# The last layer of a batch inside the next batches' feed-forward, packed triangles, and two heads' scores in row halves

**Profile.** How to read it: one execution, slowest core, us unless ns; L and a number is a source line. 1 busy time by engine, 2 the same in 40 slices (tenths; PEclk the granted TensorE clock), 3 DMA queues, 4 the chain that set the end, 5 groups by cost and what they waited for, 6 DMA issues and landing times.

```text
span 626.7 us, 7342 instructions
## 1 busy us (share of the span) xinstructions
PE 500.3 (80%) x2438; PEld 327.5 (52%) x2454; DVE 391.5 (62%) x782; ACT 223.7 (36%) x447; POOL 230.1 (37%) x162
## 2 busy tenths in 40 slices
PE   3564897997887877799898889698896797799753
PEld 2332455455455344466555556466465466468532
DVE  3956688886575778979879555435524745453443
ACT  2301461562441541212222352346645525530231
POOL 3682324223301024663656534611343234343320
PEclk9866998998998898899999979899567759755557
DMA  8888555555443000100000100000101000010010
GB/s 300 202 182 251 89 118 135 109 126 142 94 105 70 5 2 0 33 1 1 1 0 1 25 10 0 1 1 9 26 1 35 1 33 1 0 35 1 1 35 33
DMA packets 29608, 34.65 MB, mean 55 GB/s; under 512 B 11928, under 2 KB 25688, under 8 KB 27992
## 3 DMA queue, kind: packets, MB, share of 16 engines
q1 hardware_dynamic: 29552, 33.92, 21.9%
HBM read 25.32 MB, written 8.59 MB: 54 GB/s over the span
## 4 chain that ended last, share of the span: by engine, by line
PE 45%; DVE 17%; ACT 8%; POOL 6%; issue 4%; DMA 1%; DVEq 0%; ACTq 0%; POOLq 0%
PE dve_bank L1633 6%; PE dve_bank L1589 5%; PE act_bank L1644 5%; PE act_bank L1378 4%; PE act_bank L1568 3%; PE dve_bank L1568 3%; PE dve_bank L1378 3%; PE act_bank L1359 2%; POOL arena L598 2%; POOL arena L600 2%; PE act_bank L1421 2%; DVE arena L1089 2%; ACT arena L833 2%; PE dve_bank L1408 2%; PE dve_bank L1412 2%
## 5 line engine op out<-in xcount | busy, mean ns | idle before, releaser
L591 POOL TENSOR_TENSOR arena<-arena,small 128x1408 f32<-128x1408 f32 (+2 forms) x19 | 40.0, 2106 | 91.8 <-DVE small L1081 91.8
L1019 DVE TENSOR_REDUCE arena<-dve_bank 128x4 f32<-128x512 f32 x64 | 42.5, 689 | 41.9 <-PE dve_bank L1412 41.6
L690 ACT ACTIVATE arena<-act_bank 128x512 f32<-128x512 f32 (+2 forms) x72 | 34.6, 502 | 95.1 <-PE act_bank L1557 45.3
L1236 DVE SCALAR_TENSOR_TENSOR arena<-dve_bank,arena 128x512 f32<-128x512 f32 (+1 forms) x64 | 29.2, 488 | 62.5 <-PE dve_bank L1633 50.9
L1633 PE MATMUL dve_bank<-arena,ctxT 64*128 64x512 f32 (+3 forms) x128 | 58.3, 612 | 9.4 <-DVE arena L1236 9.4
L600 POOL TENSOR_TENSOR arena<-arena,small 128x1408 f32<-128x1408 f32 (+2 forms) x19 | 37.4, 1968 | 60.4 <-DVE arena L1110 40.8
L737 ACT ACTIVATE arena<-act_bank 128x512 f32<-128x512 f32 x64 | 35.4, 598 | 59.1 <-PE act_bank L1421 57.8
L1589 PE MATMUL dve_bank<-wdT,arena 128*128 128x256 f32 x192 | 50.5, 409 | 5.5 <-ACT arena L690 4.7
L1644 PE MATMUL act_bank<-arena 128*128 128x65 f32 x320 | 50.5, 330 | 0.5 <-issue 0.5
L1644 PEld LDWEIGHTS act_bank<-arena 128*128 128x128 f32 x320 | 48.9, 244 | 3.4 <-issue 3.0
L1359 PE MATMUL act_bank<-ident,arena 128*128 128x128 f32 x128 | 24.3, 352 | 32.9 <-ACT arena L833 16.2
(11 more groups left out here) (193 smaller groups left out, 984.1 us busy)
## 6 DMA issues: line engine op xcount, KB each, us to landing
k_parts<-arena SPq DMA_DIRECT2D x8, 384.0 KB, 2.6
q_parts<-arena SPq DMA_DIRECT2D x8, 384.0 KB, 3.3
arena<-k_parts SPq DMA_DIRECT2D x24, 128.0 KB, 3.8
arena<-k_parts SPq DMA_DIRECT2D x8, 384.0 KB, 5.2
arena<-q_parts SPq DMA_DIRECT2D x8, 384.0 KB, 7.3
xres<-in_x SPq DMA_DIRECT2D x4, 512.0 KB, 9.7
ctxT<-in_ctxT SPq DMA_DIRECT2D x4, 512.0 KB, 9.9
arena<-q_parts SPq DMA_DIRECT2D x8, 256.0 KB, 8.1
```

Source lines behind the costliest of these rows:

```text
L591: pool.tensor_tensor(blocks(xs), blocks(src), bc(recip, nb, BLK), ALU.mult).then_inc(q_scaled, 1)
L1019: dve.tensor_reduce(mx[:, kt, t, 4 * g:4 * g + 4], bank()[:, :].rearrange("p (h k) -> p h k", h=4), AX.X, ALU.max).then_inc(dve_read, 1)
```

**Starting point.**

- time, median of 3: 624.63 us
- profiled execution: time, span: 628.4 us, 626.7 us
- mean granted clock of TensorE: 0.838
- TensorE matmul busy: 500.3 us (80%)
- VectorE busy: 391.5 us (62%)
- ScalarE busy: 223.7 us (36%)
- GpSimd busy: 230.1 us (37%)
- chain that ended last: TensorE 45%, VectorE 17%, ScalarE 8%, GpSimd 6%

**Task.**

```python
x = x + L0_xattn(layernorm(x), ctx, ctx, mask, ...)
x = x + L0_ffn(layernorm(x), w_gate, w_up, w_down)
x = x + L1_xattn(layernorm(x), ctx, ctx, ...)
x = x + L1_ffn(layernorm(x), weight)

# L0_ffn: q() is blockwise FP4
h = silu(q(x) @ q(w_gate).T) * (q(x) @ q(w_up).T)
y = q(h) @ q(w_down).T

# L1_xattn, per head
log_D = tril(cs[:, None] - cs[None, :]) + ig            # cs = cumsum(log_sigmoid(fg))
Dm    = exp(log_D - max(log_D, axis=-1))
C     = (q @ k.T) / sqrt(64) * Dm
h     = (C / (max(|sum(C)|, exp(-max_log_D)) + 1e-6)) @ v  # then normed per head

# L1_ffn
xh = x @ hadamard;  y = quant4(xh) @ ternary(weight).T
```

**Modification.** The templates and `plan()` go; `ORDER` is one literal list. In it the second attention and the last layer of batch 0, and the second attention of batch 1, stand between the feed-forward's pairs 4 to 7; the stages of the attention are ordered anew too. The tiles of the second attention and the last layer get memory of their own (the arena grows from 31008 to 32032 words; other tiles move onto masks and weights that are no longer used), so that they may be alive with the feed-forward's. Dm and the product are kept as packed triangles of 1280 words, with a buffer for each of the four heads. The statistics of the layer norms have four slots for two. `scores` treats two heads at once, whose operands lie in partitions 0 to 63 and 64 to 127, in turn.

```diff
+NL = 4
+OFF = (0, 512, 1024, 896)
+TRI = 1280
...
-ORDER = plan()
+ORDER = [
...
+    ("gateup", (1, 0)), ("turn0", 3), ("gateup", (1, 1)), ("ln2", 2), ("xturn", 3), ("gateup", (2, 3)),
...
+    ("hturn", 3), ("gatecols", 0), ("decay", (0, 0)), ("decay", (0, 1)), ("xscale", 6), ("down", 3),
+    ("decay", (0, 2)), ("decay", (0, 3)), ("scores", (0, 0)), ("hgrid", 4), ("gather", (0, 0)),
+    ("scores", (0, 1)), ("xturn", 5), ("gather", (0, 1)), ("gather", (0, 2)), ("ln3s", 1), ("ln3a", 1),
+    ("xgrid", 6), ("xscale", 7), ("gather", (0, 3)), ("x3turn", 1), ("centre", 0), ("norm", 0), ("norm2", 0),
+    ("gateup", (5, 0)), ("gateup", (5, 2)), ("mtops", 1), ("gates", 1), ("gatelog", 1), ("gateup", (5, 3)),
+    ("gateup", (5, 1)), ("gaterows", 1), ("ln4s", 0), ("hturn", 4), ("hscale", 5), ("xturn", 6),
...
+    ("hscale", 6), ("scores", (1, 0)), ("scores", (1, 1)), ("gather", (1, 0)), ("gather", (1, 1)), ("hgrid", 6),
+    ("last", 0), ("gather", (1, 2)), ("gather", (1, 3)), ("centre", 1), ("norm", 1), ("down", 5),
+    ("gateup", (7, 0)), ("ln3s", 2), ("norm2", 1), ("gateup", (7, 1)), ("gateup", (7, 3)), ("gateup", (7, 2)),
...
+    ("hturn", 6), ("down", 6), ("gaterows", 2), ("gatelog", 2), ("spread", 1), ("hturn", 7), ("down", 7),
+    ("ln3s", 3), ("gatecols", 2), ("decay", (2, 0)), ("decay", (2, 1)), ("ln3a", 3), ("quant4", 1),
...
+    ("turnq", 3), ("last", 3),
+]
...
-        dec = [c3([TB, S]) for _ in range(2)]
-        cmat = [c4([TB, S]), c3([TB, S])]
+        dec = [c1([TRI]) for _ in range(H1)]
+        cmat = [c1([TRI]) for _ in range(H1 - 1)]
+        cmat.append(cx([TRI]))
...
# GpSimd, decay
-                dv = dec[i % 2][:, :, 0:P]
-                pool.affine_select(out=dv, in_=dv, compare_op=ALU.is_ge, fill=0.0, base=0,
-                                   pattern=[[0, TB], [1, P]], channel_multiplier=-1).then_inc(d_ready, 1)
+                three = arena[:, at:at + 3 * S].rearrange("p (t n) -> p t n", t=3)[:, :, 0:P]
+                pool.affine_select(out=three, in_=three, compare_op=ALU.is_ge, fill=0.0, base=0,
+                                   pattern=[[0, 3], [1, P]], channel_multiplier=-1)
+                fourth = dec[i % H1][:, OFF[3]:OFF[3] + P]
+                pool.affine_select(out=fourth, in_=fourth, compare_op=ALU.is_ge, fill=0.0, base=0,
+                                   pattern=[[1, P]], channel_multiplier=-1).then_inc(d_ready, 1)
...
# ScalarE, decay
-                if i >= 2:
-                    act.wait_ge(c_ready, i - 1)
-                else:
-                    act.wait_ge(hid_ready, 2 * NT)
-                    act.wait_ge(q_scaled, scaled_no["hscale", NT // 2 - 2 + i])
+                if i >= H1:
+                    act.wait_ge(c_ready, i - H1 + 1)
...
# VectorE, scores
+                b, u = bu
+                dve.wait_ge(d_ready, H1 * b + 2 * u + 2)
+                if b >= 1:
+                    dve.wait_ge(act_full, act_banks["gather", (b - 1, 2 * u + 1)])
                 for kt in range(TB):
                     m = S - kt * P
-                    dve.scalar_tensor_tensor(out=cmat[i % 2][:, kt, 0:m], in0=bank()[:, 0:m],
-                                             scalar=DH ** -0.5, in1=dec[i % 2][:, kt, 0:m],
-                                             op0=ALU.mult, op1=ALU.mult).then_inc(dve_read, 1)
+                    part = slice(OFF[kt], OFF[kt] + m)
+                    for h in (2 * u, 2 * u + 1):
+                        dve.scalar_tensor_tensor(out=cmat[h][:, part], in0=bank()[:, 0:m],
+                                                 scalar=DH ** -0.5, in1=dec[h][:, part],
+                                                 op0=ALU.mult, op1=ALU.mult).then_inc(dve_read, 1)
...
# TensorE, scores
-                part = slice(par * DH, (par + 1) * DH)
                 for kt in range(TB):
-                    pe.matmul(dve_bank()[:, 0:S - kt * P], ctxT[part, u, b * S + kt * P:b * S + (kt + 1) * P],
-                              x3T[b % 2][part, u, kt * P:S], start=True, stop=True).then_inc(dve_full, 1)
+                    for part in (slice(0, DH), slice(DH, P)):
+                        pe.matmul(dve_bank()[:, 0:S - kt * P], ctxT[part, u, b * S + kt * P:b * S + (kt + 1) * P],
+                                  x3T[b % 2][part, u, kt * P:S], start=True, stop=True).then_inc(dve_full, 1)
```

More of the change, by code:

```diff
@@ L92 @@
-BATCH = (
[6 rows of a table removed]
[L99 to L172, removed]
@@ L175 @@
-ORDER = plan()
+ORDER = [
+    ("xt", 0), ("ln1s", 0), ("ln1a", 0), ("split", 0), ("ln1s", 1), ("ln1a", 1), ("project", 0), ("project", 1),
+    ("split", 1), ("xbias", 0), ("values", 0), ("masks", 0), ("xt", 1), ("xbias", 1), ("krows", 0),
+    ("attend", -1), ("project", 2), ("masksT", 0), ("mchain", 0), ("split", 2), ("project", 3), ("wscale", 0),
+    ("maxima", 0), ("ln1s", 2), ("wgrid", 0), ("attend", 0), ("mchain", 1), ("maxima", 1), ("ln1a", 2),
+    ("lift", 0), ("wturn", 0), ("split", 3), ("ln1s", 3), ("xt", 2), ("ln1a", 3), ("project", 4), ("attend", 1),
+    ("mchain", 2), ("maxima", 2), ("leave", 0), ("lift", 1), ("split", 4), ("values", 1), ("leave", 1),
+    ("wscale", 1), ("project", 5), ("attend", 2), ("split", 5), ("turn0", 0), ("mchain", 3), ("wgrid", 1),
+    ("lift", 2), ("xbias", 2), ("maxima", 3), ("xt", 3), ("out0", 0), ("project", 6), ("attend", 3),
+    ("wturn", 1), ("mchain", 4), ("split", 6), ("ln2", 0), ("leave", 2), ("xbias", 3), ("lift", 3),
+    ("leave", 3), ("values", 2), ("turn0", 1), ("wscale", 2), ("project", 7), ("maxima", 4), ("attend", 4),
+    ("mchain", 5), ("lift", 4), ("maxima", 5), ("split", 7), ("out0", 1), ("attend", 5), ("mchain", 6),
+    ("wgrid", 2), ("values", 3), ("leave", 4), ("maxima", 6), ("ln2", 1), ("lift", 5), ("leave", 5),
+    ("wturn", 2), ("attend", 6), ("mchain", 7), ("wgrid", 3), ("maxima", 7), ("turn0", 2), ("out0", 2),
+    ("lift", 6), ("leave", 6), ("wturn", 3), ("attend", 7), ("lift", 7), ("xscale", 0), ("xgrid", 0),
+    ("xturn", 0), ("xscale", 1), ("leave", 7), ("xgrid", 1), ("gateup", (0, 1)), ("xscale", 2),
+    ("gateup", (0, 2)), ("xturn", 1), ("gateup", (0, 3)), ("xgrid", 2), ("gateup", (0, 0)), ("xturn", 2),
+    ("hscale", 0), ("xscale", 3), ("gateup", (1, 3)), ("gateup", (1, 2)), ("xgrid", 3), ("hgrid", 0),
+    ("gateup", (1, 0)), ("turn0", 3), ("gateup", (1, 1)), ("ln2", 2), ("xturn", 3), ("gateup", (2, 3)),
+    ("gateup", (2, 2)), ("hscale", 1), ("out0", 3), ("hgrid", 1), ("hturn", 0), ("down", 0), ("gateup", (2, 0)),
+    ("xscale", 4), ("gateup", (2, 1)), ("xgrid", 4), ("hscale", 2), ("gateup", (3, 1)), ("gateup", (3, 3)),
+    ("hturn", 1), ("gateup", (3, 0)), ("xturn", 4), ("hgrid", 2), ("gateup", (3, 2)), ("gateup", (4, 3)),
+    ("ln2", 3), ("down", 1), ("ln3s", 0), ("ln3a", 0), ("x3turn", 0), ("hscale", 3), ("xscale", 5),
+    ("hgrid", 3), ("xgrid", 5), ("l1setup", 0), ("mtops", 0), ("hturn", 2), ("gates", 0), ("gatelog", 0),
+    ("down", 2), ("gaterows", 0), ("gateup", (4, 1)), ("gateup", (4, 2)), ("gateup", (4, 0)), ("hscale", 4),
+    ("hturn", 3), ("gatecols", 0), ("decay", (0, 0)), ("decay", (0, 1)), ("xscale", 6), ("down", 3),
[4 more added lines that the diff above has]
+    ("gateup", (5, 1)), ("gaterows", 1), ("ln4s", 0), ("hturn", 4), ("hscale", 5), ("xturn", 6),
+    ("gateup", (6, 3)), ("gateup", (6, 2)), ("gatecols", 1), ("xgrid", 7), ("hgrid", 5), ("gateup", (6, 1)),
+    ("spread", 0), ("gateup", (6, 0)), ("decay", (1, 0)), ("l1setup", 1), ("decay", (1, 1)), ("quant4", 0),
+    ("down", 4), ("decay", (1, 2)), ("hturn", 5), ("round4", 0), ("turnq", 0), ("xturn", 7), ("decay", (1, 3)),
+    ("hscale", 6), ("scores", (1, 0)), ("scores", (1, 1)), ("gather", (1, 0)), ("gather", (1, 1)), ("hgrid", 6),
+    ("last", 0), ("gather", (1, 2)), ("gather", (1, 3)), ("centre", 1), ("norm", 1), ("down", 5),
+    ("gateup", (7, 0)), ("ln3s", 2), ("norm2", 1), ("gateup", (7, 1)), ("gateup", (7, 3)), ("gateup", (7, 2)),
+    ("hscale", 7), ("ln4s", 1), ("hgrid", 7), ("mtops", 2), ("ln3a", 2), ("x3turn", 2), ("gates", 2),
+    ("hturn", 6), ("down", 6), ("gaterows", 2), ("gatelog", 2), ("spread", 1), ("hturn", 7), ("down", 7),
+    ("ln3s", 3), ("gatecols", 2), ("decay", (2, 0)), ("decay", (2, 1)), ("ln3a", 3), ("quant4", 1),
+    ("scores", (2, 0)), ("round4", 1), ("x3turn", 3), ("decay", (2, 2)), ("decay", (2, 3)), ("gates", 3),
+    ("gatelog", 3), ("turnq", 1), ("mtops", 3), ("scores", (2, 1)), ("gather", (2, 0)), ("gather", (2, 1)),
+    ("gather", (2, 2)), ("gaterows", 3), ("gatecols", 3), ("last", 1), ("gather", (2, 3)), ("decay", (3, 0)),
+    ("decay", (3, 1)), ("centre", 2), ("norm", 2), ("decay", (3, 2)), ("decay", (3, 3)), ("scores", (3, 0)),
+    ("norm2", 2), ("scores", (3, 1)), ("gather", (3, 0)), ("gather", (3, 1)), ("gather", (3, 2)),
+    ("gather", (3, 3)), ("ln4s", 2), ("spread", 2), ("centre", 3), ("norm", 3), ("quant4", 2), ("norm2", 3),
+    ("round4", 2), ("turnq", 2), ("ln4s", 3), ("spread", 3), ("last", 2), ("quant4", 3), ("round4", 3),
```

(110 more changed lines are left out.)

53 lines of the change are left out of this document (15 added, 38 removed), and 9 rows, old and new, of tables (BATCH, UNIT).

**After the run.** The changed kernel takes 590.53 us (median of 5 executions, 583.87 to 599.35) against 625.71 us for the kernel before (median of 5), 35.2 us less. The executions of the changed kernel differ by 2.6% among themselves, and the time goes with the granted clock: 583.87 us at 0.883, 599.35 us at 0.857. The profiled execution (span 597.6 us) is the longest of the five, so the traces show less of the gain than the medians.

The account below looks back on a forecast made before the run. TensorE was taken to bound the kernel where the change acts; -19 - 20 - 15 - 5 + 5 = -54 us took 624.6 to about 570 us, with 546 to 600 us in 8 cases of 10.

Parts of the forecast that it names:

- Overlap of row halves: Score matmuls, 56.1 us of TensorE after 400 us: issued in turn to both row halves they overlap, counted as 20 us saved.
- The clock beside the feed-forward: About half of the last layer, 75 us of TensorE, moved beside the feed-forward runs at 0.95 instead of 0.71, saving 19 us.
- Idle time filled: TensorE's idle 30.1 us (400 to 580) and 15.5 us (260 to 400): separate buffers and other work fill 15 us.
- The new start: The start, where 28.9 of 60 us are idle: its new order may give 5 us.
- Table loads: ScalarE's Exp alternating with Silu: some 16 table switches of 1.28 us, 20 us, of which 5 reach TensorE as a cost.

Follow-up runs that it names:

- the heads in turn: The changed kernel, but with the four score matmuls of one head issued before the other's, on TensorE and VectorE alike: 611.09 us, ratio 0.9765 to the kernel before.

**Why the prediction was right on the direction and 20 us too low.**

The kernel took 590.5 us where 570 were forecast, inside the range of 546 to 600. The main cause of the gain is the row halves, that is, score matmuls issued in turn to the upper and the lower 64 rows: the same kernel with the scores of one head before those of the other took 611.1 us, 20.6 more, out of 35.2 in all (by the ratios to the kernel before, 0.9366 and 0.9765, about 25 out of 40). The other 14.3 us are the new list as a whole, with the second attention of batches 0 and 1 and the last layer of batch 0 beside the feed-forward: from 625.35 us, with the new memory alone, to 611.1. The new memory by itself gave nothing (ratio 0.9983), but it makes the overlap in time possible. The row halves don't do it alone: with them and the new memory, but the old list, the kernel took 637.3 us.

Point by point:

- **Overlap of row halves, forecast 20 us.** With one head's scores after the other's the kernel took 20.6 us more. The forecast had the size, but not all of the way: the score matmuls shrank by 11.0 us of busy time, and the other 5.5 us of TensorE's saving came with a higher mean clock (0.857 against 0.839). That VectorE limits the gain was foreseen and is seen: at full clock a pair of heads takes 4.36 instead of 4.86 us, at half clock 6.35 instead of 8.63. The Trainium skill, "TensorEngine Tiling (Array Packing)", section "Key Properties", says that tiles of the array "can execute LdWeights and Matmul in parallel", and its section "PSUM Bottleneck" that this speeds up TensorE but not the reading of the results. The trace agrees with the first: 128 matmuls of 596 ns, 76.3 us one by one, took 39.7 us, a factor of 1.92, where with one head after the other 128 of 566 ns, 72.4 us, took 50.7, a factor of 1.43. It agrees with the second in that the pair's 4.36 us at full clock are hardly more than VectorE's eight reads, 3.9 us.
- **The clock beside the feed-forward, forecast 19 us.** This is the step that failed: "If that half of the 149.9 us, 75 us, then runs at 0.95 instead of 0.71, it shrinks by a quarter." Neither clock in it was that of the stages that moved. In the kernel before, the granted clock is 0.77 on average from 400 to 490 us, where the scores and gathers of batches 0 and 1 lie, and 0.64 from 490 to 580, where those of 2 and 3 lie; 0.71 is the mean of both. From 0.77 the forecast would have been 14 us (an estimate, 75 x (1 - 0.77 / 0.95)). And the new place didn't bring 0.95. With everything of the change but the row halves the mean clock was 0.839, against 0.838 before, and TensorE was busy 495.0 instead of 500.3 us: 5.3 us less in place of 19. From 348 to 368 us, in the middle of the feed-forward, the changed kernel's clock is at 0.50 (1.2 GHz) with TensorE busy all the time; there stand a pair's scores on 64 of 128 rows and batch 0's gathers of 65 columns. (With one head's scores after the other's it was the same, 0.51 from 348 to 376 us.) Batch 0's four gathers took 16.0 us where they had taken 9.6 behind the feed-forward; batch 1's ran at 1.00 and took 9.3 us where they had taken 11.7; all of them together took 59.4 instead of 50.5. With three gate and up products between batch 0's gathers the clock stayed at 1.00 there in the profiled execution. But that kernel took 589.9 us, no less that can be measured: TensorE then waited 4.49 us for the layer norm of the next batch. Why batch 0's stretch fell to half clock and batch 1's did not stays open.
- **Idle time filled, forecast 15 us.** Without the row halves TensorE was idle 610.2 - 495.0 = 115.2 us against 126.4 before, 11.2 us less; right in kind and a little too high. What the overlap is worth depends on the order it is compared with. With row halves and joined stages, but the second attention and the last layer wholly behind the feed-forward, the kernel took 637.3 us in the old order and 667.0 us in the order that the new list has at its end, with TensorE idle 175.9 us in the latter.
- **The new start, forecast 5 us.** It brought nothing that shows. The first gate product starts at 232.1 us, and at 236.3 in the kernel without row halves, against 233.1 before.
- **Table loads, forecast 16 for 20 us, of which 5 reach TensorE.** There are 7 more (19 against 12), 9.0 us at 1.283 us each; ScalarE's busy time rose by 7.2 us. No run isolates what reached TensorE.
- **Not in the sum: the joined score stages.** A pair's scores wait for both heads' decay matrices. With the new memory and the old list, joining them took the kernel from 625.35 to 652.6 us, 27 us, and VectorE's wait for these matrices from 11.2 to 39.0 us; the row halves give back less there (637.3 us with them). The row halves need the joined stages, and the joined stages need other work beside them; so the two parts of the change aren't independent, and 20.6 and 14.3 us are their shares in this order of adding them only.

The sum without the failed term is -54 + 19 = -35 us, and -35.2 was measured by the medians (about -40 by the ratio). The closeness is partly luck: the start gave nothing and the idle time 3.8 us less than forecast, while TensorE's busy time fell by 5.3 us even without the row halves (500.3 to 495.0), and the cost of the joined stages was in no term.

On the clock, the Trainium skill, "TensorE: Matmul & The Clock Gate", section "What's actually happening", says that activity releases the throttle and that it has the two levels 1.2 and 2.4 GHz. The two levels are what is seen here. Busy time alone, though, doesn't tell the level: from 348 to 368 us the changed kernel's window has TensorE busy 20.00 of 20.00 us, at 0.50:

```profile
348.00:368.00 20.00, 20.00 (x86) 17.84 (x83) 10.42 (x29) 4.14 (x12) 8.72 (x6) 0.50 0.00 1
```

**What to carry to other kernels.**

Putting a stage beside another doesn't by itself give it the other's clock. Here one batch's scores and gathers ran at half clock in the middle of the feed-forward and the next batch's at full clock. Read the clock of the very stages that will move, in windows of their own: the mean over the last layer was 0.71, but the half that moved already had 0.77. Before counting on a higher clock, name what the engine would do in the time saved; here it was the layer norm that wasn't ready.

Matmuls on 64 rows should go to the two halves in turn. Here that was worth 2.3 us a pair at half clock (8.63 to 6.35) and 0.5 us at full clock (4.86 to 4.36), where the engine that reads the products leaves little room. If it needs both heads at once, provide other work to cover the longer wait: in the old list the joining cost 27 us and the halves gave back 15.

**What was unexpected of the hardware.**

The granted clock fell to 0.50 while TensorE was busy 100% of the time by the records, from 348 to 368 us, during score matmuls on 64 rows and gathers with 65 columns, and rose again with the transposes and gate products that followed (1.00 from 370 us on). The same mix for the next batch, from 420 to 439 us, ran at 1.00, and one stretch of the same list, from 520 to 560 us, was at 0.50 in one kernel's profiled execution and at 0.72 in another's. Executions of one kernel spread with it: those of the changed kernel went from 583.87 us at a clock of 0.883 to 599.35 at 0.857, and those with the gathers apart from 579.76 us (0.903) to 592.01 (0.87), while those with the heads in turn stayed within 1 us (0.838 to 0.841). What decides in which execution the clock holds is left open.
